# Indirect transfers two at a time on alternating semaphores, and one softmax exponential moved from GpSimd to ScalarE

## The diff under test

The scatters of the sorts, the scatters of the pairs and the gathers of the pairs each get two semaphores ("lanes"). Transfer i increments lane i mod 2, and before it is issued POOL waits until that lane has the increments of all its earlier transfers, so at most two of a kind are under way. The readers wait on both lanes. The scatters that bring the first layer's results home stay as they were. The power on POOL is gone, with its constant tile; ScalarE computes the same exponentials in late slot 31.

```diff
+LANES = 2
-        scattered2 = [sem(f"scattered2_{p}") for p in range(PARTS2)]
+        scattered2 = [sem(f"scattered2_{i}") for i in range(LANES)]
-        gathered2 = [sem(f"gathered2_{k}") for k in range(SEQS)]
+        gathered2 = [sem(f"gathered2_{i}") for i in range(LANES)]
-        scattered = [sem(f"scattered{h}") for h in range(PARTS)]
+        scattered = [[sem(f"scattered{h}_{i}") for i in range(LANES)] for h in range(PARTS)]
+
+        def lane_free(eng, lanes, i):
+
+            wait(eng, lanes[i % LANES], 16 * (i // LANES))
+            return lanes[i % LANES]
+
+        def landed(eng, lanes, n):
+            for i, lane in enumerate(lanes):
+                wait(eng, lane, 16 * ((n - i + LANES - 1) // LANES))
...
             for h, n in enumerate((slice(0, FULL), slice(FULL, SORTED))):
-                sp.wait_ge(scattered[h], 16 * PT[h])
+                landed(sp, scattered[h], PT[h])
...
-                sp.wait_ge(scattered2[p], 16 * TOPK1 * TPS * len(PART2[p]))
+                landed(sp, scattered2, TOPK1 * TPS * (PART2[p][-1] + 1))
...
-                for t in range(P0[h], P0[h] + PT[h]):
+                for i, t in enumerate(range(P0[h], P0[h] + PT[h])):
+                    lane = lane_free(pool, scattered[h], i)
                     pool.indirect_dma_start(
                         sorted_rows, bass.IndirectOffsetOnAxis(ap=slot[:, t:t + 1], axis=0),
-                        rows[:, t, :], None).then_inc(scattered[h], 16)
+                        rows[:, t, :], None).then_inc(lane, 16)
...
-            def powers(p):
-                n = TPS * len(PART2[p])
-                pool.wait_ge(s["c_lgm"], p + 1)
-                pool.tensor_tensor(e1[:, 0:n, :], euler[:, 0:n * E1].rearrange("p (t e) -> p t e", e=E1),
-                                   lg[:, tiles2_of(p), :], ALU.pow).then_inc(s["c_exp"], 1)
...
                 for t in range(TPS):
                     for r in range(TOPK1):
+                        lane = lane_free(pool, scattered2, TOPK1 * (TPS * k + t) + r)
                         pool.indirect_dma_start(
                             pairs_x[p], bass.IndirectOffsetOnAxis(ap=slot2[:, r, TPS * k + t:TPS * k + t + 1], axis=0),
-                            rsrc[k][:, t, r, :], None).then_inc(scattered2[p], 16)
+                            rsrc[k][:, t, r, :], None).then_inc(lane, 16)
...
                     for t in range(TPS):
+                        lane = lane_free(pool, gathered2, TPS * (TOPK1 * k + r) + t)
                         pool.indirect_dma_start(
                             gab[k % GABS][:, r, t, :], None, pairs_y[p],
-                            bass.IndirectOffsetOnAxis(ap=slot2[:, r, TPS * k + t:TPS * k + t + 1], axis=0)).then_inc(gathered2[k], 16)
+                            bass.IndirectOffsetOnAxis(ap=slot2[:, r, TPS * k + t:TPS * k + t + 1], axis=0)).then_inc(lane, 16)
...
-                if n == LG_AT:
-                    powers(0)
...
-                    act.wait_ge(scattered2[0], 16 * TOPK1 * TPS * len(PART2[0]))
+                    landed(act, scattered2, TOPK1 * TPS * (PART2[0][-1] + 1))
...
+                if n == LG_AT + 2:
+                    router_exp(0)
...
-                dve.wait_ge(gathered2[j], 16 * TOPK1 * TPS)
+                landed(dve, gathered2, TOPK1 * TPS * (j + 1))
```

More of the change, by code:

```diff
@@ L214, in gated_recurrent_moe_two_layers @@
         e1 = sb("e1", [P, PT2, E1])
-        euler = sb("euler", [P, PT2 * E1])
         pr = sb("pr", [P, PT2, E1])
@@ L486, in gather_pairs @@
                     for t in range(TPS):
+                        lane = lane_free(pool, gathered2, TPS * (TOPK1 * k + r) + t)
                         pool.indirect_dma_start(
                             gab[k % GABS][:, r, t, :], None, pairs_y[p],
-                            bass.IndirectOffsetOnAxis(ap=slot2[:, r, TPS * k + t:TPS * k + t + 1], axis=0)).then_inc(gathered2[k], 16)
-            pool.memset(euler[:, :], math.e).then_inc(s["c_const"], 1)
+                            bass.IndirectOffsetOnAxis(ap=slot2[:, r, TPS * k + t:TPS * k + t + 1], axis=0)).then_inc(lane, 16)
             pool.memset(again[:, :, :], 1.0).then_inc(s["c_const"], 1)
-            pool.wait_ge(s["c_const"], 2)
+            pool.wait_ge(s["c_const"], 1)
             pool.memset(again[:, :, 0:1], 0.0).then_inc(s["c_const"], 1)
@@ L496, in _ @@
             pool.memset(step2[:, 1, :], float(P)).then_inc(s["c_const"], 1)
-            pool.wait_ge(s["c_const"], 5)
+            pool.wait_ge(s["c_const"], 4)
             pool.memset(step2[:, 0, 1:E1 - 1:2], float(W13 // PAIRS // P - 1)).then_inc(s["c_const"], 1)
@@ L1435, in counted @@
                 n = TPS * len(PART2[p])
-                dve.wait_ge(s["c_const"], 6)
+                dve.wait_ge(s["c_const"], 5)
                 link(nc.vector.tensor_scalar(both[:, :, :].rearrange("p e t -> p t e"), rank[:, :, :], float(TOPK1), None, ALU.is_lt))
```

## The computation

```python
xn = _layernorm(x, axis=-1)
s = _L0_attn_ref(xn, ...)     # gated recurrence: h = a*h + sigmoid(g)*tanh(v), over time
g = _silu(_L0_ffn_ref(xn, ...))  # 4 groups of 2 experts, best group, both experts weighted
x = x + s * g
xn = _layernorm(x, axis=-1)
s = _L1_attn_ref(xn, ...)     # causal linear attention, q and k through elu + 1
g = _silu(_L1_ffn_ref(xn, ...))  # below
x = x + s * g

# the second layer's experts
scores = softmax(xt @ gate_w.T, axis=1)
top_scores, sel = top_k(scores, 2)
routed_in = xt[token_idx] * top_scores_sorted[:, None]     # sorted by expert
h = silu(xe @ w1[e]) * (xe @ w3[e]); out_routed += h @ w2[e]   # for each of 8 experts
out = silu(xt @ w1s) * (xt @ w3s) @ w2s                    # shared expert
out = out.at[token_idx].add(out_routed)
```

## Where the time went without the edit

| | |
|---|---|
| time, median of three | 529.27 us |
| profiled execution | 526.05 us, span 524.2 us, mean granted TensorE clock 0.833 |
| TensorE, matmul | 372.5 us busy, 71% |
| DVE | 239.7 us, 46% |
| POOL | 228.9 us, 44%, of it 196.6 us in 195 indirect transfers |
| ACT | 221.8 us, 42% |
| idle before POOL's gathers, on a DMA store | 53.2 us |
| idle before POOL's pair scatters, on DVE's rows | 56.1 us |
| the power on POOL | 10.6 us, once |

### One profiled run, no edit

How to read it: one execution, slowest core, us unless ns; L and a number is a source line. 1 busy time by engine, 2 the same in 40 slices (tenths; PEclk the granted TensorE clock), 3 DMA queues, 4 the chain that set the end, 5 groups by cost and what they waited for, 6 DMA issues and landing times.

```text
span 524.2 us, 6617 instructions
## 1 busy us (share of the span) xinstructions
PE 372.5 (71%) x1965; PEld 300.9 (57%) x1965; DVE 239.7 (46%) x735; ACT 221.8 (42%) x439; POOL 228.9 (44%) x244
## 2 busy tenths in 40 slices
PE   7988869949978885558677795569632399837750
PEld 6654458838867773447566584458421378726430
DVE  6979743413553564558259422045530352100582
ACT  3759725424554435242532763262220175513320
POOL 3467740252342495733724727300677100370372
PEclk9769979988998889665768999587786599977995
DMA  8993139510200002350150326120221151222342
GB/s 246 212 377 92 47 107 365 194 40 21 86 17 16 16 10 78 99 141 11 50 136 27 105 71 163 29 61 1 64 83 50 40 135 61 71 54 73 89 106 60
DMA packets 57872, 48.55 MB, mean 93 GB/s; under 512 B 4673, under 2 KB 54081, under 8 KB 57457
## 3 DMA queue, kind: packets, MB, share of 16 engines
q1 hardware_dynamic: 51600, 35.31, 23.3%
q0 software_dynamic: 6240, 12.84, 8.2%
HBM read 22.67 MB, written 25.47 MB: 92 GB/s over the span
## 4 chain that ended last, share of the span: by engine, by line
PE 42%; another core or an unknown queue 15%; DVE 14%; ACT 11%; issue 8%; POOL 6%; DMA 1%; SPq 0%; POOLq 0%; ACTq 0%; DVEq 0%
PE ps L1001 7%; PE ps L884 5%; PE ps L1029 3%; POOL sorted_sb L487 3%; PE ps L866 3%; PE ps L864 2%; PE ps L805 2%; PE ps L865 2%; PE ps L894 2%; POOL e L468 2%; PE ps L1007 1%; PE ps L789 1%; PE ps L971 1%; PE ps L1014 1%
## 5 line engine op out<-in xcount | busy, mean ns | idle before, releaser
L477 POOL DMA_INDIRECT pairs_x<-rows,slot x40 | 41.0, 1026 | 67.6 <-DVE rows L1490 56.1
L454 POOL DMA_INDIRECT home_y<-sorted_sb,home x35 | 34.5, 986 | 81.7 <-ACT sorted_sb L621 49.7
L1001 PE MATMUL ps<-w13s,xT 128*128 x184 | 53.6, 442 | 22.2 <-issue 12.2
L1572 DVE TENSOR_TENSOR hq<-sgq,ps 128x512 f32<-128x512 f32 (+1 forms) x32 | 21.4, 670 | 90.1 <-ACT sgq L694 66.1
L487 POOL DMA_INDIRECT w0d<-pairs_y,slot x32 | 30.4, 951 | 62.4 <-DMA pairs_y<-xs_even 53.2
L1001 PEld LDWEIGHTS ps<-w13s,xT 128*128 128x128 f32 x184 | 38.9, 223 | 29.4 <-issue 23.8
L884 PEld LDWEIGHTS ps<-w0d,h0T 128*128 128x128 f32 x280 | 41.1, 213 | 14.0 <-issue 10.9
L884 PE MATMUL ps<-w0d,h0T 128*128 x280 | 41.8, 298 | 9.6 <-ACT sorted_sb L621 9.6
L616 ACT COPY h0T<-ps 128x512 f32<-128x512 f32 x35 | 20.5, 587 | 59.8 <-PE ps L894 45.3
L487 POOL DMA_INDIRECT sorted_sb<-pairs_y,slot x32 | 32.5, 1017 | 29.1 <-DVE zf L1581 19.6
L1370 DVE TENSOR_TENSOR sx_rest<-ps,sx_round 128x128 fp32r<-128x128 f32 x35 | 10.2, 292 | 73.6 <-ACT sx_round L607 66.9
(11 more groups left out here) (252 smaller groups left out, 856.2 us busy)
## 6 DMA issues: line engine op xcount, KB each, us to landing
pairs_x<-zero_rows SPq DMA_DIRECT2D x4, 1536.0 KB, 12.8
sorted_rows<-zero_rows SPq DMA_DIRECT2D x1, 2358.0 KB, 18.2
xa<-in_x SPq DMA_DIRECT2D x8, 256.0 KB, 5.0
w_raw<-in_gate_up SPq DMA_DIRECT2D x1, 2048.0 KB, 15.3
xnT<-home_y SPq DMA_DIRECT2D x8, 256.0 KB, 2.8
xs_even<-pairs_x SPq DMA_DIRECT2D x4, 512.0 KB, 4.7
sorted_sb<-pairs_x SPq DMA_DIRECT2D x4, 512.0 KB, 5.3
out_x<-xa SPq DMA_DIRECT2D x8, 256.0 KB
```

The source lines that it names most:

```text
L454: pool.indirect_dma_start(home_y, bass.IndirectOffsetOnAxis(ap=home[:, n:n + 1], axis=0), sorted_sb[:, n, 0:P], None).then_inc(y_home[0 if ...
L477: pool.indirect_dma_start(pairs_x[p], bass.IndirectOffsetOnAxis(ap=slot2[:, r, TPS * k + t:TPS * k + t + 1], axis=0), rsrc[k][:, t, r, :], ...
L1001: last = pe.matmul(ps[:, GATE + t // 2, o:o + 2 * P].rearrange("p (a c) -> p a c", c=P), xT[:, q % 2, t * P:(t + 1) * P], w13s[:, bass.ds( ...
```

## Expected

The prediction took POOL's indirect transfers to bind the second half as much as TensorE; +4 (gathers) +1 (scatters' waits) +1 (gather stalls) -0.7 (exponential) made about +5 us on 529.3, taken as 533 us, range 527 to 541.

## Timing with the edit

New time over old: 0.912, so faster.

The kernel after takes 478.66 us in the median of 10 runs (474.65 to 483.67), the kernel before 524.65 us in the median of its 10 (520.36 to 534.64). The ratio is 0.912, with a 95% interval of 0.908 to 0.917: 46 us less, where 4 us more was forecast.

What follows compares the result with a forecast made beforehand.

Steps and rivals of the forecast that it cites:

- roughly 110 of POOL's transfers: Second half, pairs' scatters and gathers, the last sixteen running back to back to 513.84 us: these transfers set the time.
- A wait of 0.06 us for each gather: Pairs' gathers: two per 2.62 us is 1.31 us each against 1.25, nearly 4 us over 64 gathers.
- The sorts' scatters hardly count: Sorts' scatters near 30 to 40 us meet full DMA engines, but late slots end well after, so little counts.
- The power: Exponential moved from POOL to ACT: at most 1.2 us comes back, some 0.5 us is given back, net -0.7 us.
- The way to the other side: Whole kernel: landings under 2.4 us throughout, no lane ever waits, only the power's 1.2 us remain: 528 us.

## Review

### Why the prediction was wrong

**The main cause.** When POOL issues indirect transfers back to back, one every 1.25 to 1.28 us, the semaphore signals of TensorE (PE) arrive late, and later the longer the stream goes on. PE's turn of the keys ended at 385.36 us, and ACT, which waited for it, got the signal at 414.00 us. In the chain of the kernel before, such waits are 15%, 79 us; in that of the kernel after, 2%, 10 us. It is the spacing of the transfers that does it: with no lanes but a pause behind each transfer, which put gathers 1.50 us apart, the kernel took 477.75 us, like the kernel with two lanes (478.66). With four lanes, which hold POOL for 6.3 us in all and leave most transfers 1.25 us apart, it took 517.97 us. The two lanes (two semaphores used in turn, so that a transfer waits for the landing of the one before the last) work because their waits slow POOL down.

**The step that failed: the unnamed waits had no term in the sum.** The prediction said that roughly 110 of POOL's transfers set the time of the second half, and asked only how much longer POOL's streams get. The chain of the kernel before gave POOL 6% and landings 1%. It had 15% on "another core or an unknown queue", in pieces of 7 to 16 us between 320 and 336 and between 384 and 414 us. On one core there is no other core, and these pieces began within POOL's streams, while the other engines stood idle for most of them. I gave them no term; they were the largest thing that the change touched, and nearly all of them went.

**A wait of 0.06 us for each gather was too little.** The prediction took a landing of 2.49 us from the last gather and DVE's start 2.62 us after it, and made +4 us of that for 64 gathers. In the kernel after, the last 16 gathers start from 441.13 to 467.15 us, 1.73 us apart, where before they were 1.39 us apart (492.92 to 513.84) and not 1.25: 0.34 us more for each. Three landings there are signalled 3.76 to 3.97 us after the start. It isn't that the signal of a landing comes late. The records of the packets show the data of these three complete only 3.4 to 3.7 us after the start, where most gathers of the kernel before had theirs complete after 2.1 to 2.3 us, in the midst of a stream too. The late ones ran beside stores on SyncE's queue; no run shows whether that is the reason. POOL's waits at the lanes came to 65 us, where the prediction had some 5 us for them. They aren't free: landings are 15%, 71 us, of the chain of the kernel after. The 46 us are what is left of the gain when these are paid.

**"The sorts' scatters hardly count" was nearly right.** The last of these scatters, which sort the first layer's rows, started at 81.63 us and not at 71.74, and the last scatter home at 207.69 instead of 203.82: 4 us late by then, and up to 313 us the kernel after is behind.

**The power gave little, as forecast.** The prediction had 0.7 us for moving the exponential from POOL to ScalarE. With only that done the kernel took 525.38 us against 527.72, ratio 0.992 with an interval from 0.985 to 0.999: 1 to 8 us. The two loads of activation tables of 1.28 us each and the exponential of 0.26 us did fit in: the late slot that has them took 6.7 us from one copy to the next, against 7.0 us in the kernel before.

**The way to the other side was too small.** The best case had the lanes never wait, and 528 us. What came was a mechanism that the sum did not hold at all. No run of the change was needed to suspect it: a copy in ACT that starts 28.7 us after its only source ended stood in the trace of before.

**Scatters do it as well as gathers.** With lanes on the gathers alone the kernel took 504.10 us, ratio 0.944, half to three quarters of the gain. With lanes on the scatters home too, which the change had left as they were, it took 471.15 us, and the unnamed wait of 9.2 us beside them went.

**Still open.** No run shows where PE's signals are held up, nor why only PE's are: in the same streams those of ACT and DVE are recorded 0.01 us after their instructions. The ends of matmuls are modelled in the trace, so it doesn't tell whether PE makes its update late or the update travels late. The Trainium skill's page "DMA: Bandwidth & Descriptors" (section "Why a DMA increments its semaphore by 16 and not by 1") says that each transfer issued by GpSimd has all 16 DMA engines post an increment. The trace fits: of 6240 packets on POOL's queue for 195 transfers, 32 each, 3120 carry 4 bytes, 16 for each transfer. These increments may crowd out PE's at one transfer every 1.25 us and not at one every 1.50 us, but that is argued and not shown, and it leaves open why ACT's and DVE's come in time; a transfer with fewer increments was not tried.

### What to carry to other kernels

On a single core, time that the profile puts down to another core or an unknown queue is a finding: look up what its consumer reads, when the producer ended, and which engine alone was busy in between. If it is POOL with indirect transfers in a row and the producer is PE, start them some 1.5 us apart from the first on, by a wait for the one before the last or by a little other work on POOL. More is too much: with pauses of 0.76 us, 1.99 us apart, POOL itself became the limit and the kernel took 509.68 us. A change that makes one engine wait can't be costed by that engine's waits alone.

### What the runs showed of the hardware

- Indirect transfers of 128 rows started every 1.25 to 1.28 us delay the signals of PE to ACT and DVE by up to 28.7 us in a stream of 32. Started every 1.50 us, they delay them by 2.3 us at most. The signals of ACT, DVE and POOL's own instructions are not delayed in any of the eight kernels (0.02 us at most).
- The delay grows within a stream and outlasts a change from scatters to gathers: with unpaced scatters ahead of gathers some 1.45 us apart, waits of 12.9 and 5.6 us fell on the gathers, and a signal came 23.2 us late.
- It is no matter of the two profiled executions alone: the medians of ten runs differ by 46 us, like the spans (524.2 and 476.5 us).
- The granted TensorE clock fell with it: in the two stretches from 313 to 415 us it was 0.73 and 0.75 where PE waited for signals to come round, and 0.93 and 0.96 in the kernel after.
